# Macaron block, eight cores: late copies on VectorE, back silu from its table, small transfers after the gate weights, new orders

**Trace summary.** The page is one execution under the profiler, slowest core; times in us unless marked ns, Lnnn a source line. Parts: engine busy times, 40 slices in busy tenths (PEclk is TensorE's granted clock), DMA queues, the critical chain, the costliest instruction groups (busy, mean ns, idle before and its releaser), DMA issues.

```text
span 57.9 us, 2026 instructions; the slowest of 8 cores (57.4 to 57.9 us)
## 1 busy us (share of the span) xinstructions
PE 52.4 (91%) x823; PEld 39.7 (69%) x823; DVE 45.5 (79%) x131; ACT 38.5 (66%) x85; POOL 23.5 (41%) x60
## 2 busy tenths in 40 slices
PE   4999299999999999999999999999999999689930
PEld 4996289989786764565666547766769946488920
DVE  3344869996879999999898999996837249999930
ACT  0170578038887999999979899769999555424100
POOL 2990349589989896218100000032170702220000
PEclk9999999999999999999999999999999999999999
DMA  0697820000000000000000000000000000001031
GB/s 0 172 155 146 222 62 0 11 0 0 0 0 11 11 0 0 6 0 11 0 0 0 0 11 0 0 0 11 0 0 0 11 0 0 0 0 45 0 91 45
DMA packets 2217, 1.48 MB, mean 26 GB/s; under 512 B 496, under 2 KB 2208, under 8 KB 2208
## 3 DMA queue, kind: packets, MB, share of 16 engines
q1 hardware_dynamic: 1776, 1.16, 9.0%
q10 hardware_dynamic: 432, 0.20, 1.2%
HBM read 1.09 MB, written 0.26 MB: 23 GB/s over the span
## 4 chain that ended last, share of the span: by engine, by line
PE 73%; DMA 8%; DVE 7%; ACT 5%; issue 1%; SPq 1%; DVEq 0%
PE banks L366 68%; DMA x_rows<-words 8%; PE banks L398 3%; ACT L660 2%; PE banks L548 2%; DVE triples L699 2%; ACT q_shifted L644 1%; DVE ln_low L714 1%; DVE back_hu L732 1%; DVE back_h L721 1%; SPq L339 1%; ACT mixed L653 1%; SPq L338 1%; DVE x_att L782 1%; DVE attended L774 1%
## 5 line engine op out<-in xcount | busy, mean ns | idle before, releaser
L649 ACT ACTIVATE probs<-banks 128x1024 f32<-128x1024 f32 (+1 forms) x20 | 18.2, 947 | 1.4 <-PE banks L366 1.3
L757 DVE TENSOR_REDUCE m_part<-banks 128x4 f16<-128x1024 f32 (+7 forms) x16 | 15.0, 982 | 0.5 <-PE banks L366 0.5
L882 POOL TENSOR_TENSOR ln_rstd<-ln_mv,neg_rest_ 128x1 f32<-128x1 f32 x12 | 6.6, 559 | 8.2 <-DVE ln_mv L704 6.4
L366 PE MATMUL banks<-probs,v_diag 128*32 128x128 f32 x288 | 9.5, 275 | 0.0
L366 PEld LDWEIGHTS banks<-probs,v_diag 128*32 128x32 f32 x288 | 7.3, 109 | 1.4 <-issue 0.8
L882 POOL TENSOR_TENSOR inner_rstd<-inner_mv,neg_rest_ 128x1 f32<-128x1 f32 x4 | 2.2, 554 | 14.8 <-DVE inner_mv L704 14.8
L366 PE MATMUL banks<-q_shifted,k_diag 64*128 64x256 f16 x72 | 6.8, 273 | 0.1
L366 PE MATMUL banks<-k_diag,q_rows 64*128 64x512 f16 (+7 forms) x48 | 6.7, 320 | 0.1
L757 DVE TENSOR_REDUCE m_stat<-banks 128x4 f16<-128x256 f32 (+7 forms) x8 | 5.5, 745 | 0.0
L366 PE MATMUL banks<-const-bfloat16-1.0 128*128 128x128 bf16 x45 | 4.6, 291 | 0.8 <-PEq L963 0.8
L366 PEld LDWEIGHTS banks<-const-bfloat16-1.0 128*128 128x128 bf16 x45 | 4.4, 139 | 0.8 <-issue 0.8
(11 more groups left out here) (116 smaller groups left out, 120.8 us busy)
## 6 DMA issues: line engine op xcount, KB each, us to landing
wg_i<-words SPq DMA_DIRECT2D x1, 192.0 KB, 4.5
wu_i<-words SPq DMA_DIRECT2D x1, 192.0 KB, 4.8
wd_i<-words SPq DMA_DIRECT2D x1, 192.0 KB, 4.9
x_rows<-words SPq DMA_DIRECT2D x1, 128.0 KB, 4.4
out<-y SPq DMA_DIRECT2D x2, 64.0 KB, 1.7
out<-y ACTq DMA_DIRECT2D x2, 64.0 KB, 1.7
bias_f<-words SPq DMA_DIRECT2D x1, 72.0 KB, 3.9
x_rows<-words SPq DMA_DIRECT2D x1, 64.0 KB, 1.9
```

Source lines behind the costliest of these rows:

```text
L366: return mm(ps, w, x, start=start, stop=True, skip_group_check=True)
L649: return activate(probs[w][:, e, :, 0:n, :].rearrange("p a n c -> p a (n c)"), banks("logits", w, e)[:, :, 0:2 * ROWS * n], ACT.Exp)
L757: return v.tensor_reduce(o, banks("scores", t, c)[:, :, 0:WIDE * (z - a)].rearrange("p a (u b k) -> p a b u k", b=IN_PAIR, k=KB), AX.XY, A ...
L882: return g_.tensor_tensor(ln[name]["rstd"][:, i:i + 1], ln[name]["mv"][:, i, 1:2], neg_rest_[:, :], ALU.pow)
```

**Old kernel.**

- time, median of 3: 59.16 us (59.15 to 59.26)
- profiled execution: 59.58 us, span 57.9 us
- busy of the span: PE, DVE, ACT, POOL: 91%, 79%, 66%, 41%
- granted TensorE clock: full in all slices, 8 cores
- chain that ended last: PE 73%, DMA 8%, DVE 7%, ACT 5%
- gate weights, issue to landing: 192 KB, 4.5 us
- x, tiles 2 and 3: 128 KB, 4.4 us

**Task.**

```python
x = x + 0.5 * ffn(layernorm(x))          # front
x = x + attn(layernorm(x))
x = x + 0.5 * ffn(layernorm(x))          # back

def ffn(x):                              # 128 -> 384 -> 128, int32 weights / 127
    gate, up = x @ wg.T, x @ wu.T
    return (silu(gate) * up) @ wd.T

def attn(x):                             # 16 query heads, 4 key/value heads, head size 8
    q, k, v = x @ Wq + bq, x @ Wk + bk, x @ Wv + bv
    p = softmax(where(causal, q @ k.T / sqrt(8), NEG_INF))
    o = layernorm(p @ v) * ln_g + ln_b   # over all 128 values of a token
    return o @ Wo + bo
```

**Modification.**

- Loads: tiles 2 and 3 of x come in two transfers instead of one, the second after the up weights. SyncE then waits until the gate weights have landed, and only after that issues the small table, the key/value weights, the biases, the query weights and the output weights (query weights stood first before).
- These copies go from ScalarE to VectorE: `turned` of the inner norm for tiles 0 to 2, `m_rows` 7, `o_copy` 3, `high` of the third norm for tiles 1 and 0.
- The back block's silu is ScalarE's table function; the table is loaded after the last exponential. The `gated` step falls away in the back block.
- All five orders, and the banks, are new.

```diff
             sp.dma_start(x_rows[:, 0, :], x[0:P, :]).then_inc(landed["x0"], 16)
             sp.dma_start(wg_i[:, :], wg).then_inc(landed["wg"], 16)
-            sp.dma_start(x_rows[:, 2:4, :], x[2 * P:4 * P, :].rearrange("(i p) d -> p i d", p=P)).then_inc(landed["x2"], 16)
+            sp.dma_start(x_rows[:, 2, :], x[2 * P:3 * P, :]).then_inc(landed["x2"], 16)
             sp.dma_start(wu_i[:, :], wu).then_inc(landed["wu"], 16)
+            sp.dma_start(x_rows[:, 3, :], x[3 * P:4 * P, :]).then_inc(landed["x3"], 16)
             sp.dma_start(wd_i[:, :], wd).then_inc(landed["wd"], 16)
-            sp.dma_start(wq_f[:, :], wq).then_inc(landed["wq"], 16)
+            sp.wait_ge(landed["wg"], 16)
             sp.dma_start(small_s[:, :], small).then_inc(landed["small"], 16)
             sp.dma_start(wkv_f[:, :, :], wkv).then_inc(landed["wkv"], 16)
             sp.dma_start(bias_f[0:BIAS_ROWS, :], bias).then_inc(landed["bias"], 16)
+            sp.dma_start(wq_f[:, :], wq).then_inc(landed["wq"], 16)
             sp.dma_start(wo_f[:, :], wo).then_inc(landed["wo"], 16)
...
 SCALAR_ORDER (start)
-    gate_weights.0 high.ln1.1 high.ln1.0 up_weights.0 silu.front.1 high.ln1.2 silu.front.0 down_weights.0 silu.front.2
-    q_weights.0 bq_scaled.0 high.ln1.3 ...
+    high.ln1.1 gate_weights.0 high.ln1.0 up_weights.0 silu.front.1 high.ln1.2 silu.front.0 down_weights.0 q_weights.0
+    silu.front.2 bq_scaled.0 high.ln1.3 ...
 SCALAR_ORDER (end)
-    exp.4.2 exp.5.1 exp.5.0 exp.5.2 m_rows.6 exp.6.0 exp.6.2 o_copy.2 turned.inner.0 turned.inner.1 exp.6.3 m_rows.7
-    exp.6.1 exp.7.3 turned.inner.2 exp.7.1 exp.7.0 exp.7.2 o_copy.3 high.ln3.1 high.ln3.0 high.ln3.2 tanh.back.1
-    turned.inner.3 tanh.back.2 tanh.back.0 high.ln3.3 tanh.back.3.0 tanh.back.3.1 tanh.back.3.2
+    exp.4.2 exp.5.2 m_rows.6 exp.5.1 exp.5.0 exp.6.3 exp.6.0 o_copy.2 exp.6.1 exp.6.2 exp.7.2 exp.7.3 exp.7.1 exp.7.0
+    silu_table.0 high.ln3.2 silu.back.1 turned.inner.3 silu.back.2 silu.back.0 high.ln3.3 silu.back.3.0 silu.back.3.1
+    silu.back.3.2
 VECTOR_ORDER (start)
-    stats.ln1.0 aggr.ln1.0 stats.ln1.1 aggr.ln1.1 norm.ln1.1 norm.ln1.0 gate_more.0 stats.ln1.2 aggr.ln1.2 low.ln1.1
-    low.ln1.0 stats.ln1.3 norm.ln1.2 up_more.0 aggr.ln1.3 low.ln1.2 hmul.front.1.0 norm.ln1.3 hmul.front.0.0
+    stats.ln1.0 aggr.ln1.0 stats.ln1.1 aggr.ln1.1 norm.ln1.1 norm.ln1.0 stats.ln1.2 aggr.ln1.2 gate_more.0 low.ln1.1
+    low.ln1.0 norm.ln1.2 up_more.0 stats.ln1.3 aggr.ln1.3 low.ln1.2 hmul.front.1.0 hmul.front.0.0 norm.ln1.3
 VECTOR_ORDER (end)
-    norm.ln3.1 norm.ln3.2 low.ln3.1 recip.3 attend.3 stats.inner.3 low.ln3.0 aggr.inner.3 gated.back.1 low.ln3.2 x_att.3
-    stats.ln3.3 aggr.ln3.3 hmul.back.1.0 gated.back.2 norm.ln3.3 gated.back.0 residual.back.1 low.ln3.3 hmul.back.2.0
-    hmul.back.0.0 gated.back.3.0 gated.back.3.1 hmul.back.3.0 gated.back.3.2 hmul.back.3.1 hmul.back.3.2 residual.back.2
-    residual.back.0 residual.back.3
+    x_att.2 aggr.ln3.0 aggr.ln3.1 stats.ln3.2 aggr.ln3.2 norm.ln3.2 norm.ln3.1 norm.ln3.0 o_copy_v.3 high_v.ln3.1 low.ln3.1
+    recip.3 attend.3 low.ln3.2 stats.inner.3 aggr.inner.3 high_v.ln3.0 hmul.back.1.0 x_att.3 stats.ln3.3 aggr.ln3.3
+    low.ln3.0 hmul.back.2.0 norm.ln3.3 residual.back.1 low.ln3.3 hmul.back.0.0 residual.back.2 hmul.back.3.0 hmul.back.3.1
+    hmul.back.3.2 residual.back.0 residual.back.3
 PE_ORDER (end)
-    up.back.1/3 proj.3/4 gate.back.2/2 gate.back.0/5 down.back.1.0/4 turn.ln3.3/2 up.back.2/3 up.back.0/5
-    gate_up.back.3.0/4 gate_up.back.3.1/2 gate_up.back.3.2/6 down.back.2.0/3 down.back.0.0/5 down.back.3.0/4
-    down.back.3.1/4 down.back.3.2/4
+    gate.back.1/4 turn.inner.3/7 up.back.1/1 proj.3/4 gate.back.2/5 up.back.2/1 down.back.1.0/7 gate.back.0/6 up.back.0/0
+    turn.ln3.3/1 down.back.2.0/5 gate_up.back.3.0/4 gate_up.back.3.1/1 gate_up.back.3.2/6 down.back.0.0/0 down.back.3.0/7
+    down.back.3.1/7 down.back.3.2/7
...
+            def high_v(name, i):
+                once.wait_ge(*after("turn", name, i))
+                return v.tensor_copy(high[name][:, i, :], bank("turn", name, i)[:, 0:P])
+
+            def m_rows_v(w):
+                once.wait_ge(*after("mq", w))
+                return v.tensor_copy(q_shifted[:, 2 * w:2 * w + 2, :, :].rearrange("p t g q -> p (t g q)"), bank("mq", w)[:, 0:2 * ROWS])
+
+            def o_copy_v(i):
+                once.wait_ge(*after(*LAST_MIX[i]))
+                return v.tensor_copy(mixed[:, i, :, :].rearrange("p x (t q) -> p x t q", q=KB), mix_sums(i).rearrange("p (t x q) -> p x t q", x=2, q=KB))
+
+            def turned_v(name, i):
+                once.wait_ge(*after("turn", name, i))
+                return v.tensor_copy(turned[name][:, i, :], bank("turn", name, i)[:, 0:P])
```

More of the change, by code:

```diff
@@ L51 @@
     warm.43/7 warm.44/7 gate.front.1/2 gate.front.0/1 turn.ln1.2/0 up.front.1/3 up.front.0/4 gate.front.2/2 up.front.2/1
[L52 to L65, removed]
@@ L66 @@
-    up.back.1/3 proj.3/4 gate.back.2/2 gate.back.0/5 down.back.1.0/4 turn.ln3.3/2 up.back.2/3 up.back.0/5
-    gate_up.back.3.0/4 gate_up.back.3.1/2 gate_up.back.3.2/6 down.back.2.0/3 down.back.0.0/5 down.back.3.0/4
-    down.back.3.1/4 down.back.3.2/4
+    down.front.1.0/3 down.front.0.0/0 turn.ln1.3/4 down.front.2.0/1 bias.0/0 gate_up.front.3.0/4 turn.ln2.1/1
+    gate_up.front.3.1/3 turn.ln2.0/0 gate_up.front.3.2/2 k.1/1 q.1/5 q.0/0 k.0/3 down.front.3.0/4 down.front.3.1/4
+    turn.ln2.2/6 down.front.3.2/4 q_spread.0/5 q.2/2 q_spread.1/4 scores.2.0/67 scores.3.0/01 scores.0.0/23 k.2/5 v.0/4
@@ new lines @@
+    scores.4.0/67 scores.1.0/01 v.1/5 scores.6.0/23 scores.5.0/67 turn.ln2.3/5 mq.1/4 q_spread.2/0 q.3/5 mq.2/4
+    scores.7.0/67 logits.1.0/01 scores.8.0/23 v.2/4 mq.0/5 mq.3/6 logits.2.0/01 scores.8.1/45 scores.9.1/67 scores.9.0/23
+    logits.3.1/45 scores.10.0/67 k.3/0 v.3/1 logits.3.0/23 scores.11.1/45 q_spread.3/0 mix.3.3/1 scores.10.1/67
+    logits.0.0/23 scores.11.0/45 mq.4/0 logits.2.1/67 scores.13.0/23 mix.1.0/0 mix.2.0/1 scores.12.0/67 logits.4.0/45
+    mix.2.1/1 mix.2.2/1 mix.1.1/0 mix.3.1/1 mix.0.0/0 logits.4.1/45 scores.13.1/23 scores.12.1/67 mix.3.2/1 mix.3.0/1
@@ new lines @@
+    mq.5/0 logits.4.2/45 scores.14.1/23 logits.5.2/01 oturn.1/6 oturn.0/7 mq.6/4 logits.5.1/23 logits.5.0/01
+    scores.14.0/45 mix.5.5/7 mix.4.0/7 mix.4.3/7 mix.5.4/7 mix.5.2/7 scores.15.0/23 logits.6.3/45 scores.15.1/01 mix.4.4/7
+    mix.4.2/7 mix.5.0/7 logits.6.0/45 logits.6.1/23 mix.4.1/7 mix.5.1/7 mix.5.3/7 turn.inner.0/6 turn.inner.1/0 mq.7/1
+    wo_mean.0/4 oturn.2/5 logits.6.2/67 logits.7.2/01 logits.7.3/23 turn.inner.2/5 proj.0/4 proj.1/6 proj.2/7
+    logits.7.1/45 logits.7.0/01 mix.6.2/6 mix.6.6/6 mix.7.5/6 mix.7.7/6 mix.7.4/6 mix.7.6/6 mix.6.0/6 mix.7.2/6 mix.6.4/6
@@ L69 @@
+    mix.6.3/6 mix.6.5/6 mix.6.1/6 mix.7.0/6 mix.7.1/6 mix.7.3/6 turn.ln3.1/7 turn.ln3.0/0 oturn.3/1 turn.ln3.2/6
+    gate.back.1/4 turn.inner.3/7 up.back.1/1 proj.3/4 gate.back.2/5 up.back.2/1 down.back.1.0/7 gate.back.0/6 up.back.0/0
+    turn.ln3.3/1 down.back.2.0/5 gate_up.back.3.0/4 gate_up.back.3.1/1 gate_up.back.3.2/6 down.back.0.0/0 down.back.3.0/7
+    down.back.3.1/7 down.back.3.2/7
 """
 SCALAR_ORDER = """
-    gate_weights.0 high.ln1.1 high.ln1.0 up_weights.0 silu.front.1 high.ln1.2 silu.front.0 down_weights.0 silu.front.2
@@ L77 @@
-    exp.6.1 exp.7.3 turned.inner.2 exp.7.1 exp.7.0 exp.7.2 o_copy.3 high.ln3.1 high.ln3.0 high.ln3.2 tanh.back.1
-    turned.inner.3 tanh.back.2 tanh.back.0 high.ln3.3 tanh.back.3.0 tanh.back.3.1 tanh.back.3.2
+    high.ln1.1 gate_weights.0 high.ln1.0 up_weights.0 silu.front.1 high.ln1.2 silu.front.0 down_weights.0 q_weights.0
+    silu.front.2 bq_scaled.0 high.ln1.3 bo_all.0 turned.ln2.1 silu.front.3.1 turned.ln2.0 silu.front.3.0 silu.front.3.2
+    k_high.1 q_high.0 q_high.1 k_high.0 turned.ln2.2 spread_copy.0 q_high.2 spread_copy.1 k_high.2 exp_table.0 v_copy.1
@@ L79 @@
+    v_copy.0 turned.ln2.3 m_rows.1 spread_copy.2 q_high.3 m_rows.2 exp.1.0 v_copy.2 m_rows.0 m_rows.3 exp.2.0 exp.3.1
+    k_high.3 v_copy.3 exp.3.0 spread_copy.3 exp.0.0 m_rows.4 exp.2.1 exp.4.0 wo_g.0 o_copy.0 exp.4.1 o_copy.1 m_rows.5
+    exp.4.2 exp.5.2 m_rows.6 exp.5.1 exp.5.0 exp.6.3 exp.6.0 o_copy.2 exp.6.1 exp.6.2 exp.7.2 exp.7.3 exp.7.1 exp.7.0
+    silu_table.0 high.ln3.2 silu.back.1 turned.inner.3 silu.back.2 silu.back.0 high.ln3.3 silu.back.3.0 silu.back.3.1
+    silu.back.3.2
 """
@@ L80 @@
 VECTOR_ORDER = """
-    stats.ln1.0 aggr.ln1.0 stats.ln1.1 aggr.ln1.1 norm.ln1.1 norm.ln1.0 gate_more.0 stats.ln1.2 aggr.ln1.2 low.ln1.1
-    low.ln1.0 stats.ln1.3 norm.ln1.2 up_more.0 aggr.ln1.3 low.ln1.2 hmul.front.1.0 norm.ln1.3 hmul.front.0.0
-    hmul.front.2.0 residual.front.1 stats.ln2.1 aggr.ln2.1 residual.front.0 stats.ln2.0 aggr.ln2.0 norm.ln2.1 low.ln1.3
-    residual.front.2 norm.ln2.0 stats.ln2.2 hmul.front.3.0 aggr.ln2.2 hmul.front.3.1 norm.ln2.2 q_low.0 hmul.front.3.2
-    k_low.0 residual.front.3 stats.ln2.3 aggr.ln2.3 rmax.1.0 rmax.2.0 rmax.3.0 norm.ln2.3 rmax.0.0 rmax.4.0 rmax.5.0
@@ new lines @@
```

(66 more changed lines are left out.)

**Predicted.** TensorE, fed by ScalarE and VectorE, was taken to set the pace mostly, with gains where it waits or the last chain runs. Sum: 59.16 - 0.35 (start) - 0.3 (middle) - 0.4 (back) = 58.1 us, range 57.4 to 58.8.

**After the run.** The kernel now needs 1.3% more time.

The changed kernel took 60.02 us (59.95 to 60.05), the one before 59.21 us in the same comparison: a ratio of 1.013, with an interval of 1.0107 to 1.0154. It is slower by 0.8 us; 58.1 us had been forecast.

The account below looks back on a forecast made before the run.

Parts of the forecast that it names:

- Start: Front of the kernel: halving tile 2's transfer and holding small loads back lets it land sooner, 0.35 us gained.
- so that only the gate weights are waited for: Front: with tile 2's 128 KB transfer halved and small loads held back, the gate weights remain the only wait; 0.35 us.
- The late query weights: Front: query weights arriving late, placed ahead of a silu, stall it; part of the 59.5 us case, slower given 0.08.
- an unlikely case: Strongest opposite case: VectorE's new work delays the last tile and late query weights stall the front; 59.5 us, slower 0.08.
- the other half: Back: three copies and the early product on VectorE delay the last tile's normalisation by a full microsecond, freed ScalarE time unused.
- Middle: Attention: four copies, about 1.1 us, leave ScalarE before its exponentials end; TensorE is busy throughout, so 0.3 us gained.
- Back: Back block: table silu without gating multiply and six down matmuls moved ahead, against added VectorE work; net gain 0.4 us.
- the 1.28 us table load: Back: loading silu's table on ScalarE fits between 45.61 us and the first copy that stays there.
- The six matmuls moved ahead: Back: one tile's six of 18 down matmuls go ahead of the last gate-and-up products, worth about 0.7 us.
- The term charged for the copies on VectorE: Back: three copies, about 0.9 us, and tile 1's product on VectorE may start the attention residual 0.3 us later.
- the multiplies that fell away: Back: every silu loses its gating multiply on VectorE; two took 0.48 us for last-tile chunks, on the latency chain.

**Why the prediction was wrong.**

**The main cause.** The change was forecast to make the kernel 1.1 us faster and made it 0.8 us slower (60.02 against 59.21 us), because the new GpSimd order puts five constant-building steps, 2.84 to 4.1 us, ahead of the reciprocal roots of the first norms; only one of the five stood there before. The norms start at 5.24 us and the first transpose at 5.64, instead of 4.84 to 5.25 before. The 37 warm-up products, matmuls that only keep TensorE busy until the norms are there, run out, and TensorE, on many cores still at its lower level of 1.2 GHz (the half pace), is idle for 0.7 us. On four of eight cores the half pace then lasted through 18 to 27 of the first gate and up products (0.107 us each instead of 0.055), which put the 36th product at 10.2 to 10.6 instead of 8.98 us and the spans at 57.9 to 58.3 us. The one core of the profiled execution that escaped both this and the wait for the query weights took 56.7 us. The kernel's time is that of the slowest core. This order alone, put into the kernel before, made it 1.9% slower (60.61 us), with three cores at 58.8 to 58.9 us and five at 57.6 us. Seven more warm-up products in the changed kernel, with the norms left as late, took the half pace away from the gate products of all cores of the profiled execution: a late norm alone does no such harm. One of that kernel's ten executions still had a core at 58.8 us, and six of 25 of the kernel before had cores at 58.6 to 59.0 us, without a trace; the new order made a slow core the rule, where it had been an exception.

The Trainium skill, page "TensorE: Matmul & The Clock Gate", section "Wait — 56ns, not 53.3ns?", gives 106.7 ns from start to start for 128 columns while the array is cold and 55.6 ns once warm; the 0.107 and 0.055 us of these traces agree. The same page of the Trainium skill, section "What's actually happening", says that the throttled state is the default and that activity releases it, which agrees with the warm-up's half pace here (4.11 us for the group of 37). The Trainium skill, page "PSUM — Partial Sum Buffer", section "Engine vs sequencer instructions", calls GpSimd's queue a strict FIFO; the trace agrees, the roots waited from about 3.4 to 4.13 us behind steps that nothing needed yet.

**Start: forecast 0.35 us gained.** A smaller transfer for tile 2 of x, and small loads held back until the gate weights had landed, were to leave the gate weights as the only wait. The statistics of tile 2 did come sooner on the slow cores, at 5.76 to 5.78 us on all cores instead of 5.69 to 6.17 before; with roots and loads put back they came at 5.24 to 5.57. But the step "so that only the gate weights are waited for" failed: the change to GpSimd's order was left out of the reckoning, and the norms became the last to arrive. Even on full-pace cores the first gate product started at 6.70 to 6.73 us, within the 6.44 to 6.92 us of before. With roots and loads put back it started at 6.19 to 6.51 us, so a gain of about 0.3 us was there to be had, from the smaller transfer and the new orders together (the two were not separated); holding the small loads back was no part of it.

**The late query weights.** The prediction named this stall, but only as half of an unlikely case; the other half, new work on VectorE that delays the last tile by a microsecond, did not happen (below). The stall was real: where the transfer was late, ScalarE waited 0.25 to 1.0 us for it with the silu of tile 2 behind, and such a core took 57.0 to 57.9 instead of 56.3 to 56.8 us. In the changed kernel the half pace hid it on the slowest cores, which did not wait there. With the roots alone put ahead of the constants again this wait ate the whole gain (59.44 us, ratio 0.9999); with the roots ahead of the constants and the loads issued without a wait the kernel took 58.38 us, ratio 0.9843. In each of the ten executions with the roots alone put back at least one core was at 57.6 us or above.

**Middle: forecast 0.3 us gained, 0.1 us measured.** Four copies were moved from ScalarE to VectorE in attention, to let ScalarE's exponentials end sooner. From the first gate product to the last attention copy it was 46.61 - 6.92 = 39.69 us before, on the slowest core, and 46.29 - 6.70 = 39.59 us after, on the best core. ScalarE's last exponentials ended 0.5 us sooner, at 45.11 instead of 45.61, of which 0.22 us come from the earlier first product of that core; the rest was lost again before the attention copy, and TensorE was busy throughout, as the prediction had it.

**Back: forecast 0.4 us gained, 0.77 us measured** (8.90 to 8.13 us from the last attention copy to the last residual). The mechanism was right: the 1.28 us table load was hidden, no gating multiply stands between silu and product, and 12 down matmuls instead of 18 follow the last gate-and-up products, 1.56 instead of 2.23 us. The six matmuls moved ahead thus gave 0.67 us, where 0.7 had been put on them. The term charged for the copies on VectorE was too large: the attention residual of tile 3 followed the attention copy by 2.87 us (49.16 - 46.29), as against 2.82 us before (49.43 - 46.61), where 0.3 us of delay had been assumed. The forecast of 0.4 us is just 0.7 less 0.3; it put nothing on the multiplies that fell away. What they gave by themselves was not measured.

**The sum.** With both faults out the kernel gained 0.9 us (59.29 to 58.38 us), near the 1.1 us of the forecast. That nearness is in part luck: the back gave about twice its term, the middle a third of its own.

**The chances.** Slower was given a chance of 0.08. The sum was built from the slowest core alone; a step whose outcome differs from core to core counts with its worst case, and neither the half pace nor the transfer was priced that way.

**What to carry to other kernels.**

Read all engines' orders in a diff up to the first work that matters, the quiet engines too: a short step on a lightly used engine can feed the first norm. Keep TensorE from going idle between its warm-up and its first real product; 0.7 us of idle time cost up to 1.6 us here, on cores that had not reached the full pace. With eight cores and the slowest one counting, look at the view of cores before any timeline: separate groups of spans, as here at 56.7, 57.0 to 57.8 and 57.9 to 58.3 us, mean that something happens on some cores only, and each group may have its own cause.

**What the runs showed of the hardware that was not expected.**

- Idle time before the full pace is reached can keep the half pace for another 3.5 to 4.5 us (first transpose at 5.64, pitch back at 0.055 us between 9.2 and 10.1 us). Every core that fell had run all of its first 37 warm-up products at half pace (4.11 us for the group); those where the group took less (3.70 to 3.96 us where the roots came late) never did, though they were then idle for longer, 0.84 to 1.11 us. Some with 4.11 us and the same 0.70 us of idle time escaped as well: their two transposes took 0.59 us instead of 0.73, so they were at full pace when work came back. What decides between these was not tried and stays open, as does the idle time that is harmless.
- The granted-clock figures read 1.00 for the very stretches with the 0.107 us pitch (7 to 10 us on core 3 of the changed kernel), so the full clock in all slices of the profile before did not exclude the half pace. The pitch of equal matmuls is the surer sign.
